# A graph attention kernel: table products on GpSimd, last two steps by groups, last stores on two queues

## The chip, the core and the metric

The kernel runs on one core of a Trainium2 chip. The core has TensorE (matrix products), VectorE, ScalarE and GpSimd (elementwise work), SyncE (which here only issues DMAs), and 16 DMA engines. Each engine works through its own instructions in order and waits on semaphores for the others. The metric is the device time of one execution in microseconds.

## What is computed

One graph attention layer over 4096 nodes with 128 features each, and a dense 4096 x 4096 adjacency matrix of int32:

```
h = maximum(layernorm(x), 0)
H = h @ W_w.T + W_b
e = (H @ a_src)[:, None] + (H @ a_dst)[None, :] + a_b
e = where(adj == 0, -inf, e)
e = where(e >= 0, e, 0.2 * e)
out = x + softmax(e, axis=1) @ H
```

The score of a pair is s_i + t_j, so its exponential is a product of a factor of the row and one of the column on either side of the leaky threshold. The kernel uses that: it needs no exponential per pair, only two masks per pair (edge and sign positive: "high"; edge and sign negative: "low") and two tables of weighted columns of H.

## The kernel before

**Tables.** `BD` holds, for each of 32 column tiles of 128 nodes, the rows of H (with a column of ones, `PAD` = 129) times the column's factor, once for the positive and once for the negative side, each split into a float16 high part (`[.., 0, :]`) and a float16 remainder (`[.., 1, :]`). A table c stands for four tiles (K = 4), so there are eight tables (C = 8). Table c is made in three parts: `products(c)`, two VectorE multiplications of 128x516 into `prod` (a ring of three, in the memory of `xn`; line 642); `tables_hi(c)` on ScalarE, which rounds to float16 (line 383); `tables_lo(c)` on VectorE, which subtracts (line 681) and adds one to `D_ready`.

**Supersteps and steps.** The 4096 output rows are taken in eight supersteps of 512 rows. A superstep has eight steps c, one for each table. In a step TensorE makes 32 matmuls (four groups g of 128 rows, four tiles k, high and low mask; lines 965 and 967) that accumulate in eight PSUM banks: group g high in bank g, low in bank 4 + g. The masks of a step are made in slot c % 4 of `lo_mask` and `hi_mask`: the signs of s_i + t_j for the four tiles, some by ScalarE (line 367), the others by VectorE (line 625), then `masks_of` on VectorE (lines 633 and 636), which combines them with the edges and adds one to `masks_ready`. `ACT_SIGNS` and `BUILD_SIGNS` say how many of the four signs ScalarE makes in even and odd steps.

**Adjacency.** A superstep's adjacency is 8 halves of 1 MB. SyncE loads the half for partitions 0 to 63 and GpSimd's queue for 64 to 127, two DMAs each (lines 239 and 841), into a ring of four slots `raw`. ScalarE converts a half to bytes (`bytes_of`, line 405, which adds one to `raw_converted`; only then may the load four halves on start), and VectorE transposes it (`turn`, line 492). That happens one superstep ahead. The first twelve halves are loaded before the loop: 0 to 3 in `raw`, 4 to 7 in `early`, which lies in the memory of `BD` and has to be converted before a table is written over it, 8 to 11 in `raw` again. Of the first eight, VectorE converts those in `DVE_HALVES` (line 575), ScalarE the others (line 314).

**Superstep 0** also makes tables 1 to 7, one per step. TensorE starts step c when the mask of step c is there; VectorE's order in such a step is signs, a transposed half, `products(c + 2)`, `tables_lo(c)`, masks.

**The end of a superstep.** For each group ScalarE evicts the high bank with a scale (`ga`, line 418), VectorE adds the scaled low bank (`acc`, line 696, in the last superstep line 749). Then the sum of both float16 parts, a reciprocal and a product (`tot`, `attn`); GpSimd adds the residual x (line 866), SyncE stores 512 rows in four DMAs of 64 KB (line 258). In the last superstep `finish` does this group by group (lines 743 to 758). The order on every engine is written out by hand.

## Time and profile before

| | us |
|---|---|
| three runs | 309.28, 309.57 (median), 312.71 |
| the profiled execution | 310.32 |
| its span | 308.7 |
| TensorE busy in it | 267.8 |
| VectorE busy | 270.7 |
| ScalarE busy | 230.6 |
| GpSimd busy | 92.8 |

The profiled execution's time is 1.6 us over its span, and 0.75 us over the median. Matmuls are pipelined: busy time of TensorE is the union of matmuls that overlap, and 32 matmuls of a step start 0.11 us apart where nothing holds them. GpSimd's busy time contains the issuing of its DMAs.

### The profile page before, as it was taken

Reading aid. Unit: us, or ns where it says so; the run is one execution under the profiler, and the core shown is the slowest. Engines: PE = TensorE matmul, PEld = TensorE weight load, DVE = VectorE, ACT = ScalarE, POOL = GpSimd, SP = SyncE. Lnnn points to the kernel's source line nnn. Section 1 sums busy time; section 2 is a strip of 40 time slices with the busy share of each in tenths; the row PEclk is TensorE's granted clock in tenths of the full one; section 3 lists DMA queues with packets and bytes.
Section 4 is the critical chain, followed back from the end, with each engine's and each line's share of the span. In section 5 each row is a group of like instructions: output and inputs, shape, how many; then the busy total and the mean of one; then the engine's idle time right before and its main releaser. Section 6 shows DMA issues by size and latency. Waiting matters only on the chain. (4 is left out here: it accounts for less than half of the span.)

```text
span 308.7 us, 6898 instructions
## 1 busy us (share of the span) xinstructions
PE 267.8 (87%) x2230; PEld 225.3 (73%) x2230; DVE 270.7 (88%) x625; ACT 230.6 (75%) x246; POOL 92.8 (30%) x164
## 2 busy tenths in 40 slices
PE   0689674959889898999999899999998899999991
PEld 0678352747678777888788788888887788888880
DVE  2988687999999789999997999999989999999914
ACT  3098646999989688997897979888978798663211
POOL 0914100122314226334642434253426130300202
PEclk9999977897999999999999999999999999999998
DMA  7999999599999999999999999999999996010101
GB/s 217 236 291 295 293 297 263 129 237 226 228 226 230 280 300 312 292 251 303 304 294 272 315 307 270 272 299 304 270 285 301 319 281 172 0 34 1 34 2 35
DMA packets 23454, 71.61 MB, mean 232 GB/s; under 512 B 4880, under 2 KB 5008, under 8 KB 23440
## 3 DMA queue, kind: packets, MB, share of 16 engines
q1 hardware_dynamic: 12560, 36.85, 44.2%
q0 software_dynamic: 10240, 33.56, 40.6%
q10 hardware_dynamic: 640, 1.05, 1.2%
q8 instruction: 4, 0.07, 0.1%
q14 instruction: 10, 0.08, 0.1%
HBM read 69.34 MB, written 2.10 MB: 231 GB/s over the span
## 5 line engine op out<-in xcount | busy, mean ns | idle before, releaser
L965 PE MATMUL ps<-BD,hi_mask 128*128 128x258 f16 x1024 | 233.8, 275 | 14.9 <-DVE hi_mask L636 10.7
L967 PE MATMUL ps<-BD,lo_mask 128*128 128x258 f16 x1024 | 233.9, 276 | 0.0
L965 PEld LDWEIGHTS ps<-BD,hi_mask 128*128 128x128 fp8e4 x1024 | 101.3, 99 | 35.8 <-issue 21.2
L841 POOL DMA_DIRECT2D raw<-in_adj x120 | 69.9, 585 | 165.0 <-ACT adj L405 141.3
L405 ACT ACTIVATE adj<-raw 128x2048 fp8e4<-128x2048 int32 x56 | 105.9, 1903 | 16.7 <-DMA raw<-in_adj 14.1
L967 PEld LDWEIGHTS ps<-BD,lo_mask 128*128 128x128 fp8e4 x1024 | 100.7, 98 | 15.7
L367 ACT ACTIVATE lo_mask<-s_bc,H 128x512 int8 (+1 forms) x103 | 82.0, 859 | 8.6 <-PE ps L967 8.6
L625 DVE TENSOR_SCALAR lo_mask<-s_bc,nt_col 128x512 uint8 (+1 forms) x153 | 71.0, 526 | 0.0
L492 DVE STREAM_TRANSPOSE AT<-adj 128x256 uint32<-128x256 uint32 x128 | 48.6, 417 | 5.7 <-ACT adj L405 3.9
L633 DVE SCALAR_TENSOR_TENSOR lo_mask<-AT,lo_mask 128x512 uint32<-128x512 uint32 x64 | 44.6, 697 | 6.0 <-ACT lo_mask L367 5.2
L636 DVE SCALAR_TENSOR_TENSOR hi_mask<-AT,lo_mask 128x512 uint32<-128x512 uint32 x64 | 45.0, 703 | 2.2
L418 ACT ACTIVATE ga<-ps,AC_col 128x258 f32<-128x258 f32 x32 | 15.2, 475 | 24.2 <-PE ps L967 24.2
L866 POOL TENSOR_TENSOR res<-attn,x_sb 128x128 f32<-128x128 f32 x32 | 18.7, 611 | 46.6 <-DVE attn L732 17.1
L901 PE MATMUL ps<-AT,w_src_bc 128*128 128x512 f32 x16 | 9.9, 727 | 4.5 <-ACT s_bc L337 3.6
L696 DVE SCALAR_TENSOR_TENSOR acc<-ps,AC_col,ga 128x258 f32<-128x258 f32 x28 | 11.9, 476 | 0.2 <-ACT ga L418 0.2
L504 DVE BATCH_NORM_STATS2 stats<-x_sb 128x6 f32<-128x128 f32 x32 | 6.9, 277 | 4.8 <-DMA x_sb<-in_x 4.8
L926 PEld LDWEIGHTS ps<-w_aug,AT 128*128 128x128 f32 x64 | 8.0, 191 | 3.1 <-ACT AT L332 1.6
L681 DVE TENSOR_TENSOR BD<-xn,BD 128x1032 f16<-128x1032 f32 x8 | 9.7, 1216 | 0.6 <-issue 0.6
L642 DVE TENSOR_TENSOR xn<-H,BD_col 128x516 f32<-128x516 f32 x16 | 10.1, 676 | 0.0
L926 PE MATMUL ps<-w_aug,AT 128*128 128x130 f32 x64 | 8.6, 278 | 1.3 <-ACT AT L332 1.3
L383 ACT ACTIVATE BD<-xn 128x1032 f16<-128x1032 f32 x8 | 8.6, 1073 | 1.4 <-DVE xn L642 1.4
L887 PE MATMUL ps<-small,Ws 128*128 128x128 f32 x1 | 0.4, 448 | 10.6 <-DVE bias_bc L531 10.6
(95 smaller groups left out, 111.7 us busy)
## 6 DMA issues: line engine op xcount, KB each, us to landing
raw<-in_adj SPq DMA_DIRECT2D x120, 256.0 KB, 8.9
raw<-in_adj POOLq DMA_DIRECT2D x120, 256.0 KB, 9.6
BD<-in_adj SPq DMA_DIRECT2D x8, 256.0 KB, 21.5
BD<-in_adj POOLq DMA_DIRECT2D x8, 256.0 KB, 24.8
out<-res SPq DMA_DIRECT2D x32, 64.0 KB, 8.1
x_sb<-in_x ACTq DMA_DIRECT2D x8, 128.0 KB, 4.7
x_sb<-in_x SPq DMA_DIRECT2D x8, 128.0 KB, 4.9
small<-in_weights SPq DMA_DIRECT2D x1, 132.5 KB, 3.5
```

Source lines behind the costliest of these rows:

```text
L367: last = nc.scalar.activation(signs[:, k], s_bc[:, bass.ds(ss * 512, 512)], ACT.Sign, bias=H[:, K * c + k, T_:T_ + 1])
L405: nc.scalar.activation(adj8[:, r % RING, :], raw[:, r % RING].rearrange("p s j -> p (s j)"), ACT.Sign, saturate=False).then_inc(raw_conver ...
L418: nc.scalar.activation(ga[:, k, :], ps[:, k, 0:2 * PAD], ACT.Copy, scale=AC_col[:, 0, bass.ds(4 * m + k, 1)]).then_inc(ga_ready, 1)
L492: last = V.transpose(at_v[:, parity, r // 2, 2 * (r % 2) + i], adj8[:, r % RING, 1024 * i:1024 * i + 1024].bitcast(u32) .rearrange("p (c b ...
L625: last = V.tensor_scalar(signs[:, k], s_bc[:, bass.ds(ss * 512, 512)], nt_col[:, K * c + k:K * c + k + 1], ONE8, ALU.is_lt, ALU.mult)
L633: V.scalar_tensor_tensor(out=lo_mask[:, r % RING], in0=adjT, scalar=EDGE, in1=lo_mask[:, r % RING], op0=ALU.bitwise_and, op1=ALU.bitwise_a ...
L636: V.scalar_tensor_tensor(out=hi_mask[:, r % RING], in0=adjT, scalar=EDGE, in1=lo_mask[:, r % RING], op0=ALU.bitwise_and, op1=ALU.bitwise_x ...
L841: pool.dma_start(home[B * q:B * q + B, h % RING], adj_q[c, k, pair, q]).then_inc(landed[h % RING], 16)
L866: nc.gpsimd.tensor_tensor(res[:, k, :], attn[:, k, :], x_sb[:, bass.ds(4 * m + k, 1), :].rearrange("p o f -> p (o f)"), ALU.add).then_inc( ...
L926: last = T.matmul(ps[:, 2 + i % 3, a * (F + 2):(a + 1) * (F + 2)], hT[:, P * t:P * t + P], w_aug[:], start=True, stop=True)
L965: T.matmul(ps[:, g, 0:2 * PAD], his[:, k, P * g:P * g + P], tables[:, K * c + k, 0], start=first, stop=final)
L967: last = T.matmul(ps[:, 4 + g, 0:2 * PAD], los[:, k, P * g:P * g + P], tables[:, K * c + k, 1], start=first, stop=final)
```

## The change

It has these parts. (1) The products of tables 1 to 7 are made by GpSimd (`prod_by_pool` tells of them): tables 1 and 2 right after the column factors, tables 3 to 7 each behind one of its loads and behind `D_ready` of the table that used the slot before. Product 0 stays on VectorE. (2) `early` lies at the end of `BD`'s memory, so that high table c waits only for the early half that its memory overlaps; half 6 is converted by ScalarE and half 7 by VectorE; low table 0 comes before the first mask. (3) In the build ScalarE makes two of four signs in every step (before: two in even, three in odd steps), and those of step 0 and 1 ahead of the loop. (4) TensorE runs seven supersteps in its loop and writes out the eighth; there the last two steps are taken together, group by group, all eight high matmuls of a group and then all eight low ones, with semaphores `last_hi` and `last_lo` after each. ScalarE evicts a group's high bank on `last_hi`, VectorE adds the low bank on `last_lo`. (5) In the last superstep VectorE adds the residual. (6) The last superstep's rows are stored in pairs of row groups: the first pair by SyncE in four DMAs, the second by SyncE and ScalarE's queue in two each.

```diff
-    DVE_HALVES = (0, 2, 4, 6)
+    DVE_HALVES = (0, 2, 4, 7)
-    BUILD_SIGNS = (2, 3)
+    BUILD_SIGNS = (2, 2)
+    out_pairs = out.rearrange("(q c b e k) f -> c e q b (k f)", q=Q, c=C, b=B, e=2, k=2)
-        early = BD_words[:, 0:RING * 2048].rearrange("p (h i j) -> p h i j", h=RING, i=2)
+        early = BD_words[:, TILES * 2 * PAD - RING * 2048:TILES * 2 * PAD].rearrange("p (h i j) -> p h i j", h=RING, i=2)
...
 SyncE
-                for m in range(FULL + 1, C):
+                for m in range(FULL + 1, C - 1):
                     store(m)
+                for e in range(2):
+                    sp.wait_ge(res_ready, 4 * (C - 1) + (2 * e + 6))
+                    for q in (QUADRANTS, SP_PART)[e]:
+                        sp.dma_start(out_pairs[C - 1, e, q], res[B * q:B * q + B, 2 * e:2 * e + 2]
+                                     .rearrange("p k f -> p (k f)")).then_inc(res_stored, 16)
...
 ScalarE
             def tables_hi(c):
-                act.wait_ge(prod_ready, c + 1)
+                if c == 0:
+                    act.wait_ge(prod_ready, 1)
+                else:
+                    act.wait_ge(prod_by_pool, c)
+                act.wait_ge(*converted(RING + c // 2))
...
-                evict(C - 1)
+                for k in range(K):
+                    act.wait_ge(last_hi, k + 1)
+                    if k == 0:
+                        act.wait_ge(sums_read, C)
+                    nc.scalar.activation(ga[:, k, :], ps[:, k, 0:2 * PAD], ACT.Copy,
+                                         scale=AC_col[:, 0, 4 * (C - 1) + k:4 * (C - 1) + k + 1]).then_inc(ga_ready, 1)
+                act.wait_ge(res_ready, 4 * C + 4)
+                for q in POOL_PART:
+                    act.dma_start(out_pairs[C - 1, 1, q], res[B * q:B * q + B, 2:4]
+                                  .rearrange("p k f -> p (k f)")).then_inc(res_stored, 16)
...
 VectorE
-            convert(6)
+            dve.wait_ge(BD_ready, 1)
+            products()
             turn_first(5)
-            dve.wait_ge(BD_ready, 1)
-            products(0)
             turn_first(6)
+            tables_lo(0)
+            convert(7)
             turn_first(7)
...
                     if build:
-                        if c + 2 < C:
-
-                            dve.wait_ge(D_ready, c)
-                            products(c + 2)
                         tables_lo(c)
...
+                        dve.wait_ge(attn_ready, 4 * m + (k + 1))
+                        V.tensor_tensor(res[:, k, :], attn[:, k, :], x_sb[:, 4 * m + k, :],
+                                        ALU.add).then_inc(res_ready, 1)
...
 GpSimd
+                def products(c):
+                    if c >= PRODS:
+                        pool.wait_ge(D_ready, c - PRODS + 1)
+                    for part in range(2):
+                        last = nc.gpsimd.tensor_tensor(
+                            prod[:, c % PRODS, part], H[:, K * c:K * c + K, 0:PAD],
+                            BD_col[:, part, K * c:K * c + K].unsqueeze(2).to_broadcast([P, K, PAD]), ALU.mult)
+                    last.then_inc(prod_by_pool, 1)
...
-                loads(0, EARLY, ADDED)
+                pool.wait_ge(BD_ready, 1)
+                products(1)
+                products(2)
+                for c in range(PRODS, C):
+                    loads(0, EARLY + c - PRODS, EARLY + c - PRODS + 1)
+                    products(c)
+                loads(0, EARLY + C - PRODS, ADDED)
...
 TensorE
+                pair = [(c, masks_for(C - 1, c)) for c in (C - 2, C - 1)]
+                for g in range(K):
+                    for part, done in ((0, last_hi), (1, last_lo)):
+                        for c, masks in pair:
+                            for k in range(K):
+                                last = T.matmul(ps[:, 4 * part + g, 0:2 * PAD], masks[part][:, k, P * g:P * g + P],
+                                                tables[:, K * c + k, part], start=False,
+                                                stop=c == C - 1 and k == K - 1)
+                        last.then_inc(done, 1)
```

On VectorE, from the flag's load to the masks of step 2, before (`xn<-H,BD_col` is a product, `BD<-xn,BD` a low table, `lo_mask<-s_bc,nt_col` a sign, `AT<-adj` a transposed half):

```order
L681 TENSOR_TENSOR BD<-xn,BD 128x8x129
L642 TENSOR_TENSOR xn<-H,BD_col 128x516 x4
L625 TENSOR_SCALAR lo_mask<-s_bc,nt_col 128x512
L642 TENSOR_TENSOR xn<-H,BD_col 128x516 x2
L681 TENSOR_TENSOR BD<-xn,BD 128x8x129
L633 SCALAR_TENSOR_TENSOR lo_mask<-AT,lo_mask 128x512
L636 SCALAR_TENSOR_TENSOR hi_mask<-AT,lo_mask 128x512
L492 STREAM_TRANSPOSE AT<-adj 128x8x32 x2
L625 TENSOR_SCALAR lo_mask<-s_bc,nt_col 128x512 x2
L642 TENSOR_TENSOR xn<-H,BD_col 128x516 x2
L681 TENSOR_TENSOR BD<-xn,BD 128x8x129
```

and now:

```order
L645 TENSOR_SCALAR lo_mask<-s_bc,nt_col 128x512 x2
L669 TENSOR_TENSOR BD<-xn,BD 128x8x129
L653 SCALAR_TENSOR_TENSOR lo_mask<-AT,lo_mask 128x512
L656 SCALAR_TENSOR_TENSOR hi_mask<-AT,lo_mask 128x512
L512 STREAM_TRANSPOSE AT<-adj 128x8x32 x2
L645 TENSOR_SCALAR lo_mask<-s_bc,nt_col 128x512 x2
L669 TENSOR_TENSOR BD<-xn,BD 128x8x129
```

The products are gone, low table 0 has moved ahead of this stretch, and step 1 has two signs.

On GpSimd, from the flag's load to the loop over supersteps, before:

```order
L853 TENSOR_LOAD flag
L853 ISA x2
L854 COMPARE_AND_BRANCH
L841 DMA raw<-in_adj 32x2x1024 x32
L872 UNCONDITIONAL_BRANCH
```

and now:

```order
L864 TENSOR_LOAD flag
L864 ISA x2
L865 COMPARE_AND_BRANCH
L877 ISA
L877 TENSOR_TENSOR xn<-H,BD_col 128x516 x4
L852 DMA raw<-in_adj 32x2x1024 x2
L877 TENSOR_TENSOR xn<-H,BD_col 128x516 x2
L852 DMA raw<-in_adj 32x2x1024 x2
```

Four products stand ahead of the first load, and then two products behind each of five loads.

On VectorE, one group of the last superstep's end, before (the second group's addition of the low bank comes ahead of the first group's last product):

```order
L749 SCALAR_TENSOR_TENSOR acc<-ps,AC_col,ga 128x258
L755 TENSOR_TENSOR tot<-acc 128x129
L758 RECIPROCAL tot<-tot 128x1
L749 SCALAR_TENSOR_TENSOR acc<-ps,AC_col,ga 128x258
L743 SCALAR_TENSOR_TENSOR attn<-tot,e_bc 128x128
```

and now:

```order
L759 SCALAR_TENSOR_TENSOR acc<-ps,AC_col,ga 128x258
L763 TENSOR_TENSOR tot<-acc 128x129
L766 RECIPROCAL tot<-tot 128x1
L768 SCALAR_TENSOR_TENSOR attn<-tot,e_bc 128x128
L772 TENSOR_TENSOR res<-attn,x_sb 128x128
```

A group is finished before the next begins, and the residual has come to this engine.

## Rows read from the trace of the kernel before

**Rows 1.** Busy time of each engine in two stretches; columns in the first row.

```profile
core 0: us, PE busy (x) PEld busy (x) DVE busy (x) ACT busy (x) POOL busy (x), PEclk, DMA share, GB/s
...
54.00:70.00 16.00, 12.15 (x95) 9.51 (x93) 15.47 (x28) 16.00 (x16) 3.58 (x7) 0.92 0.79 185
...
240.00:280.00 40.00, 39.34 (x352) 34.16 (x352) 38.51 (x84) 29.34 (x33) 6.17 (x10) 1.00 0.53 149
```

**Rows 2.** Timeline of TensorE in the build: start, length, what; idle before.

```profile
63.30 0.27 PE L965 MATMUL ps<-BD,hi_mask 128*128 128x258 f16 x1 [1.53 <-DVE hi_mask L636]
```

**Rows 3.** Timeline of VectorE from the first mask to the mask of step 7.

```profile
48.74 0.69 DVE L636 SCALAR_TENSOR_TENSOR hi_mask<-AT,lo_mask 128x512 uint32<-128x512 uint32 x1
50.02 1.23 DVE L681 TENSOR_TENSOR BD<-xn,BD 128x1032 f16<-128x1032 f32 x1 [0.59 <-issue]
...
54.01 1.28 DVE L642 TENSOR_TENSOR xn<-H,BD_col 128x516 f32<-128x516 f32 x2
55.22 1.22 DVE L681 TENSOR_TENSOR BD<-xn,BD 128x1032 f16<-128x1032 f32 x1
...
79.14 0.92 DVE L625 TENSOR_SCALAR lo_mask<-s_bc,nt_col 128x512 uint8<-128x512 f32 x2
79.94 0.76 DVE L492 STREAM_TRANSPOSE AT<-adj 128x256 uint32<-128x256 uint32 x2
...
86.23 0.69 DVE L636 SCALAR_TENSOR_TENSOR hi_mask<-AT,lo_mask 128x512 uint32<-128x512 uint32 x1
```

**Rows 4.** Timeline of all engines in the prologue.

```profile
41.73 1.23 DVE L575 TENSOR_SCALAR adj<-BD 128x2048 uint8<-128x2048 int32 x1 [0.31 <-issue]
...
45.27 1.91 ACT L314 ACTIVATE adj<-BD 128x2048 fp8e4<-128x2048 int32 x1 [3.94 <-issue]
...
51.95 0.37 PE L965 MATMUL ps<-BD,hi_mask 128*128 128x258 f16 x1 [1.46 <-DVE BD L681]
```

**Rows 5.** Timeline at two residual additions of GpSimd; then line 492, ns min/median/max.

```profile
147.66 2.88 POOL L866 TENSOR_TENSOR res<-attn,x_sb 128x128 f32<-128x128 f32 x4
...
148.19 0.83 DVE L636 SCALAR_TENSOR_TENSOR hi_mask<-AT,lo_mask 128x512 uint32<-128x512 uint32 x1
148.95 1.92 DVE L625 TENSOR_SCALAR lo_mask<-s_bc,nt_col 128x512 uint8 x3
...
236.79 1.69 POOL L866 TENSOR_TENSOR res<-attn,x_sb 128x128 f32<-128x128 f32 x4
...
237.06 1.98 DVE L633 SCALAR_TENSOR_TENSOR lo_mask<-AT,lo_mask 128x512 uint32<-128x512 uint32 x1
...
L492 DVE STREAM_TRANSPOSE AT<-adj x128: 390/416/449, 24.0 to 266.4; 128x256 uint32<-128x256 uint32 x128
```

**Rows 6.** Timeline of GpSimd: a fill of one column at the start.

```profile
0.42 0.10 POOL L1018 MEMSET const-float32-1.0<- 128x1 f32 x1
```

**Rows 7.** First conversion after the build's start; ScalarE's waits: us, times, longest.

```profile
55.69 1.88 ACT L405 ACTIVATE adj<-raw 128x2048 fp8e4<-128x2048 int32 x1
...
ACT adj L405 <- DMA raw<-in_adj: 14.1, 14, 2.2
```

**Rows 8.** Timeline of the tail.

```profile
299.76 0.49 DVE L749 SCALAR_TENSOR_TENSOR acc<-ps,AC_col,ga 128x258 f32<-128x258 f32 x1 [6.53 <-ACT ga L418]
...
301.84 0.47 ACT L418 ACTIVATE ga<-ps,AC_col 128x258 f32<-128x258 f32 x1 [0.42 <-PE ps L967]
...
302.79 0.47 DVE L749 SCALAR_TENSOR_TENSOR acc<-ps,AC_col,ga 128x258 f32<-128x258 f32 x1
...
303.95 0.35 DVE L743 SCALAR_TENSOR_TENSOR attn<-tot,e_bc 128x128 f32<-128x128 f32 x1
304.38 0.45 POOL L866 TENSOR_TENSOR res<-attn,x_sb 128x128 f32<-128x128 f32 x1 [0.34 <-DVE attn L743]
304.86 1.72 SPq L258 DMA_DIRECT2D out<-res  x4
```

**Rows 9.** Page, costliest groups: matmuls that project to H; busy, mean ns.

```profile
L926 PE MATMUL ps<-w_aug,AT 128*128 128x130 f32 x64 | 8.6, 278 | 1.3 <-ACT AT L332 1.3
```

More of the change, by code:

```diff
@@ L877, in _ @@
                 nc.gpsimd.drain()
-                for m in range(FULL + 1, C):
+                for m in range(FULL + 1, C - 1):
                     residual(m)
@@ new lines, in _ @@
+                with pe.Fori(0, C - 1) as ss:
+                    for c in range(C):
+                        step(ss, c)
+                for c in range(C - 2):
+                    step(C - 1, c)
+                pair = [(c, masks_for(C - 1, c)) for c in (C - 2, C - 1)]
+                for g in range(K):
+                    for part, done in ((0, last_hi), (1, last_lo)):
+                        for c, masks in pair:
+                            for k in range(K):
+                                last = T.matmul(ps[:, 4 * part + g, 0:2 * PAD], masks[part][:, k, P * g:P * g + P],
+                                                tables[:, K * c + k, part], start=False,
+                                                stop=c == C - 1 and k == K - 1)
+                        last.then_inc(done, 1)
```

93 lines of the change are left out of this document (44 added, 49 removed).

## The prediction

> **What bounds the kernel now.** I read the span cut into stretches first. From 240 to 280 us TensorE is busy 39.3 of 40 us; in 54 to 70 it is busy 12.2 of 16 us while VectorE is busy 15.5 and ScalarE all 16 [rows 1]. So there are two regimes: late, TensorE with its 3.6 us a step; early, in the steps that also build the tables (superstep 0, here "the build"), the engines that feed it. What TensorE waits for there is the high mask of the step, line 636 on VectorE [rows 2]. The timeline of VectorE shows the build in full: the mask of step 0 is done at 49.43, that of step 7 at 86.92 (start plus length), and between them hardly a gap [rows 3]. That is 37.5 us for seven steps, 5.4 us each, against 3.6 us that TensorE needs. After the build each superstep repeats itself: a load may start only when ScalarE has converted the half that lies in its slot, so the loads move with the steps, and ScalarE's waits for loads are 14.1 us in all [rows 7]. I therefore carry a shift of the mask of step 7 one for one to the end. The tail is VectorE, GpSimd, and four stores in a row on SyncE [rows 8].
>
> **VectorE's own work in the build.** Taken away are the products of tables 1 to 7: a pair takes 1.21 us from its start to the next instruction's [rows 3], 7 x 1.21 = 8.5 us. The low table 0, 1.2 us, goes ahead of the first mask. Added is one sign in each odd step, since ScalarE now makes two and not three: two signs take 0.80 us [rows 3], so 4 x 0.40 = 1.6 us. 37.5 - 8.5 - 1.2 + 1.6 = 29.4 us from mask 0 to mask 7, if nothing disturbs it. Transposes, masks and low tables keep their number.
>
> **The reordered prologue.** Today ScalarE converts the last half from 45.27 to 47.18 and only then makes high table 0, VectorE makes low table 0 from 50.02 [rows 3], and TensorE begins at 51.95 [rows 4]. In the changed order ScalarE converts half 6 (there at 41.7, when VectorE takes it today; 1.9 us, to 43.6), makes high table 0 to 44.7; VectorE makes low table 0 (1.2) to 45.9, converts half 7 (1.2, its data there at 45.27) to 47.1, turns it (0.8) and makes mask 0 (1.4): 49.4, what it is today. TensorE can start step 0 some 2.4 us sooner, but what it lacks next is mask 1, so I take nothing for that. That TensorE's granted clock dips in the build (0.92 on average in 54 to 70 us, 1.00 later [rows 1]) costs nothing for the same reason. The early halves moved to the end of the table's memory serve to let table 0 go ahead; no instruction costs more by it.
>
> **What GpSimd's products do to VectorE.** This is the term that decides. GpSimd has time: today it is busy 3.6 of 16 us in 54 to 70 us [rows 1]. But the trace shows that the two engines exclude each other. Four residual additions of 128x128 take 2.88 us when VectorE works beside them, and 1.69 us in another place; beside the 2.88 us a high mask takes 0.83 us where it takes 0.69 alone, and three signs take 1.92 us, where two alone take 0.92 [rows 3, 5]; in turn, one addition and one sign per 0.61 us. In the other place the additions ran without pause, and the low mask started beside them took 1.98 us, 1.29 more than it takes alone: 0.32 per addition. Transposes pay nothing: all 128 lie between 0.39 and 0.45 us [rows 5]. So an addition shuts VectorE's two-tensor and sign instructions out for 0.32 us, of which the gap between two instructions hides 0.15 (a sign pays 0.20 more, a mask 0.14).
>
> A product has 516 elements, not 128. By elements alone it shuts out for 4.03 x 0.32 = 1.29 us; if 0.10 of the 0.32 us is a fixed part (all that a fill of one column takes GpSimd [rows 6]), for 0.99 us. I take the middle, 1.15, less 0.15 hidden: 1.0 us for an instruction that hits. There are 14. The ten of tables 3 to 7 fall into the build, where of 4.2 us per step 0.7 is transposes: 10 x 0.83 x 1.0 = 8.3 us. The four of tables 1 and 2 run from 42 to 49 us, where VectorE also waits for conversions: half, 2.0 us. Together 10.3 us. Mask 7: 49.4 + 29.4 + 10.3 = 89.1 us against 86.9, **2.2 us later**. Bounds: nothing at all (GpSimd's pauses swallow it), or 14 x 1.29 = 18.1 us with nothing hidden, as beside the run of four additions.
>
> The Trainium skill (SBUF — State Buffer, section "SBUF: two separate sides") says that VectorE and GpSimd share a pair of ports under an exclusive lock, held for a whole instruction, against VectorE's instructions with two SBUF inputs or in a two-port mode; the trace agrees, and the untouched transposes fit too. Its page GPSIMD Engine Reference, section 3.1, gives 4.5 us for a GpSimd addition of 2048 elements, 2.2 ns each; an estimate from that is 1.13 us per product, and with it the mask would be 89.0 us. It also advises VectorE for elementwise work of two inputs, which speaks against this change.
>
> **GpSimd and its loads.** Its queue gets product 3 behind load 12, and so on to product 7. Behind a waiting product stand the loads of its half of the partitions; behind the product stand ScalarE's high table, then VectorE's low table and mask. Two products of 1.3 to 1.5 us and two issues of 0.5 each make 3.6 to 4.1 us a step, more with waits; it starts two tables ahead. This lies beside a VectorE step of 4.2 + 2 us, so I cost it at nothing; if VectorE lost nothing, it would set the step at 4.1, the same.
>
> **The tail.** Today the last matmul ends near 301.8, when ScalarE's last eviction begins; VectorE, a us behind, comes to the last group at 302.79, starts its last product at 303.95 (0.35), GpSimd adds from 304.38 to 304.83, and SyncE issues four stores from 304.86 for 1.72 us [rows 8]. Afterwards the last two steps are run group by group, 1.8 us each, high part first: ScalarE evicts the high part beside the low matmuls, and VectorE has 1.8 us for a chain of some 1.65. From 301.87: 0.9 to the last product (an estimate: today's 1.16 less the product of the group before, which is slipped in and shows for some 0.26), 0.35, and 0.35 again for the addition, of the same size, on VectorE: residual done at 303.5, not 304.83, **1.3 us**. Of the four last stores two go on ScalarE's queue: 0.86 us of issue, not 1.72, **0.9 us**. Together 2.2 us. The pair needs the last mask 3.6 us sooner; VectorE stood idle 6.5 us before its first eviction there [rows 8]. Consecutive matmuls into one bank, new here, are known from the projection to H: 64 of 278 ns fill only 8.6 us, so they overlap [rows 9]. TensorE's code is now unrolled behind its loop; the nearest row is VectorE's idle 0.59 us at its branch [rows 3], so 0 to 0.6 us, taken as 0; it would be late in full, since TensorE sets the pace there.
>
> **Sum.** Against the profiled execution (310.32 us): +2.2 - 2.2 = 0. The median shown is 309.57, 0.75 lower; forecast **309.6 us**, no change. I call 2% (6.2 us) the least that a measurement of this kernel tells from no change.
>
> **Rivals.**
> - *The two engines hardly collide.* Then the mask of step 7 comes at 49.4 + 29.4 = 78.8, 8.1 us sooner. The loads cannot follow wholly: the first conversion of the next superstep today starts at 55.69 [rows 7] and would start near 51, and from there loads set the pace. Between 4.7 and 8.1 I take 6: 309.6 - 6 - 2.2 = **301.4 us**. For it: the additions that ran while VectorE transposed cost nothing. Against it: every other addition in the trace cost VectorE time.
> - *Half of it.* Products mostly meet transposes and waits for semaphores: 5 us lost, mask 7 at 83.8: -3.1 - 2.2, **304.3 us**.
> - *GpSimd holds on, slower than before.* Its two products stand back to back like the four additions that locked the low mask out; if each costs VectorE the full 1.29 us plus what a broadcast operand adds, all 14 cost over 18 us: mask 7 at 96.9, +10.0 - 2.2: **317.4 us**. It decides from 16.5 us lost on (+8.4 - 2.2 is 2%). For it: the 1.98 us mask; against it: in most episodes the engines took turns.
> - *The tail does not do what it says*: VectorE's chain per group takes over 1.8 us and trails; then only the stores gain, 0.9 us: 310.9 us. I hold it within the main case.
>
> **How the numbers follow.** Main case, 6 to 14 us lost, 305.3 to 313.3 us: 0.53, forecast 309.6. Half: 0.17. No collision: 0.20. Holding on or worse than 14: 0.10. The range 301.5 to 314 leaves out about half of "no collision" and most of the last. Under 303.4: 0.19 of the rival and 0.02 of the half case, 0.21. Over 315.8: 0.08. Within 2%: 0.71.
>
> **What the new profile would show.** Product rows on GpSimd with 1.3 to 1.5 us at least, longer beside VectorE; high masks and signs in the build at up to 1.7 us each, transposes still 0.42; mask 7 ending near 89; step period after the build unchanged; the end of the last matmul 4.7 us, not 6.9, before the end of the span. If masks keep 0.69 us beside the products, the lock term is wrong and 301 us is right. If TensorE shows a gap as it leaves its loop, the fetch of its code was no nothing.

## The result, and the profile after

| | us |
|---|---|
| before, 14 runs | 311.23 median (309.28 to 314.12) |
| changed, 14 runs | 308.03 median (304.14 to 310.03) |
| ratio | 0.9883, 95% interval 0.9853 to 0.9913 |
| forecast | 309.6, no change |
| the changed kernel's profiled execution | 308.33, its span 306.7 |

The changed kernel is 1.2% faster, about 3.6 us (2.7 to 4.6 by the interval). That is less than 2%, but no change lies well outside the interval. The median of the three runs shown before the prediction, 309.57, is 1.7 us under that of the fourteen. Some executions of every kernel here run slow: medians are over all executions, a ratio is over the fast ones alone and so need not be the ratio of the two medians beside it, and the profiles of late_loads and early_again are of slow executions and are left out of the table below.

First the page of the changed kernel: instructions, busy time and mean ns, idle time before them and what ended it. Then the two windows that answer to [rows 1].

```profile
span 306.7 us, 6888 instructions
...
L993 PE MATMUL ps<-BD,hi_mask 128*128 128x258 f16 x992 | 224.5, 274 | 21.3 <-DVE hi_mask L656 13.3
...
L512 DVE STREAM_TRANSPOSE AT<-adj 128x256 uint32<-128x256 uint32 x128 | 48.5, 417 | 3.3 <-ACT adj L417 2.4
...
L877 POOL TENSOR_TENSOR xn<-H,BD_col 128x516 f32<-128x516 f32 x14 | 18.2, 1318 | 14.0 <-issue 8.8
```

```profile
54.00:70.00 16.00, 10.24 (x88) 8.26 (x86) 15.83 (x19) 13.49 (x13) 12.26 (x14) 0.99 1.04 252
240.00:280.00 40.00, 39.25 (x349) 33.96 (x350) 38.58 (x84) 30.01 (x34) 7.41 (x12) 1.00 0.54 150
```

The early regime is still VectorE's: it is busy 15.8 of 16 us, but its instructions, 28 before with the products included, are now 19. GpSimd went from 3.6 to 12.3 us busy. TensorE did less in this window than before (88 matmuls, not 95), and in the late window nearly the same (349 and 352, of which a trace can lack a few). So the products left VectorE and VectorE got no further for it.

Between these two windows lies a third, which the prediction did not read. The columns are those of [rows 1]; the kernel before comes first, then the changed one.

```profile
110.00:240.00 130.00, 124.61 (x1103) 106.84 (x1101) 123.10 (x270) 111.66 (x106) 53.85 (x91) 1.00 1.03 291
110.00:240.00 130.00, 124.50 (x1101) 106.56 (x1098) 125.07 (x270) 110.90 (x104) 50.38 (x90) 1.00 1.03 292
```

Here the DMA engines are busy all the time (share 1.03, 291 and 292 GB/s). From 240 us on, in the window that the prediction did read, the share is 0.53 and 0.54, because the last loads land at 261.4 and 261.5 us.

VectorE in the build of the changed kernel, timeline (start, length, what, idle before). It answers to [rows 3].

```profile
46.24 2.06 DVE L595 TENSOR_SCALAR adj<-BD 128x2048 uint8<-128x2048 int32 x1
...
49.87 0.69 DVE L656 SCALAR_TENSOR_TENSOR hi_mask<-AT,lo_mask 128x512 uint32<-128x512 uint32 x1
51.17 0.92 DVE L645 TENSOR_SCALAR lo_mask<-s_bc,nt_col 128x512 uint8<-128x512 f32 x2 [0.60 <-issue]
51.98 1.22 DVE L669 TENSOR_TENSOR BD<-xn,BD 128x1032 f16<-128x1032 f32 x1
53.23 2.68 DVE L653 SCALAR_TENSOR_TENSOR lo_mask<-AT,lo_mask 128x512 uint32<-128x512 uint32 x1
55.94 3.09 DVE L656 SCALAR_TENSOR_TENSOR hi_mask<-AT,lo_mask 128x512 uint32<-128x512 uint32 x1
58.96 0.76 DVE L512 STREAM_TRANSPOSE AT<-adj 128x256 uint32<-128x256 uint32 x2
...
61.67 0.69 DVE L653 SCALAR_TENSOR_TENSOR lo_mask<-AT,lo_mask 128x512 uint32<-128x512 uint32 x1
...
68.05 1.42 DVE L656 SCALAR_TENSOR_TENSOR hi_mask<-AT,lo_mask 128x512 uint32<-128x512 uint32 x1
69.39 1.78 DVE L645 TENSOR_SCALAR lo_mask<-s_bc,nt_col 128x512 uint8<-128x512 f32 x2
...
87.44 0.69 DVE L656 SCALAR_TENSOR_TENSOR hi_mask<-AT,lo_mask 128x512 uint32<-128x512 uint32 x1
```

GpSimd in the same stretch, timeline of the changed kernel.

```profile
42.17 5.05 POOL L877 TENSOR_TENSOR xn<-H,BD_col 128x516 f32<-128x516 f32 x4 [8.75 <-issue]
...
53.29 2.06 POOL L877 TENSOR_TENSOR xn<-H,BD_col 128x516 f32<-128x516 f32 x2
55.29 1.11 POOL L852 DMA_DIRECT2D raw<-in_adj  x2
56.42 2.06 POOL L877 TENSOR_TENSOR xn<-H,BD_col 128x516 f32<-128x516 f32 x2
...
61.72 3.00 POOL L877 TENSOR_TENSOR xn<-H,BD_col 128x516 f32<-128x516 f32 x2 [2.06 <-DVE BD L669]
...
67.37 3.00 POOL L877 TENSOR_TENSOR xn<-H,BD_col 128x516 f32<-128x516 f32 x2 [1.59 <-DVE BD L669]
```

Laid side by side, the two views show every loss. The mask at 53.23 stands still while two products run from 53.29 (2.06 us); it takes 2.68 us, not 0.69. The next, at 55.94, stands still through the products from 56.42: 3.09 us. From 61.72 on the engines take turns: two products in 3.00 us, and a mask of 1.42 and two signs of 1.78 us beside them, 0.73 and 0.86 more than alone. A pair of transposes keeps its 0.75 to 0.77 us. Added up from mask 0 to mask 7, VectorE loses 1.99 + 2.40 + 3 x 0.73 + 0.20 + 2 x 0.86 = 8.5 us. Ahead of mask 0 it loses 0.83 (the conversion at 46.24 took 2.06 where it takes 1.23) and 0.35, 1.2 us.

The two long episodes are not the same in every execution. after_again repeats them (2.62 and 3.09 us). build_only, whose engines run the same build in the same order, has 1.42 us for either mask and then one sign of 2.30 us, and its build is 1.0 us shorter.

ScalarE, timeline of the changed kernel; the first conversion for the next superstep answers to 55.69 in [rows 7].

```profile
49.98 1.88 ACT L417 ACTIVATE adj<-raw 128x2048 fp8e4<-128x2048 int32 x1
51.77 1.06 ACT L397 ACTIVATE BD<-xn 128x1032 f16<-128x1032 f32 x1
...
70.41 1.08 ACT L397 ACTIVATE BD<-xn 128x1032 f16<-128x1032 f32 x1 [1.31 <-POOL xn L877]
```

It begins 5.7 us sooner. ScalarE now waits for products, 0.76, 0.85, 1.31 and 1.31 us; VectorE shows no idle time for it in the build.

The tail of the changed kernel, timeline; it answers to [rows 8].

```profile
300.26 0.49 DVE L759 SCALAR_TENSOR_TENSOR acc<-ps,AC_col,ga 128x258 f32<-128x258 f32 x1
...
301.07 0.48 ACT L474 ACTIVATE ga<-ps,AC_col 128x258 f32<-128x258 f32 x1 [1.29 <-PE ps L1011]
...
302.03 0.49 DVE L759 SCALAR_TENSOR_TENSOR acc<-ps,AC_col,ga 128x258 f32<-128x258 f32 x1
302.55 0.29 DVE L763 TENSOR_TENSOR tot<-acc 128x129 f32<-128x129 f32 x1
302.88 0.16 DVE L766 RECIPROCAL tot<-tot 128x1 f32<-128x1 f32 x1
303.08 0.35 DVE L768 SCALAR_TENSOR_TENSOR attn<-tot,e_bc 128x128 f32<-128x128 f32 x1
303.46 0.29 DVE L772 TENSOR_TENSOR res<-attn,x_sb 128x128 f32<-128x128 f32 x1
303.79 0.85 ACTq L478 DMA_DIRECT2D out<-res  x2
```

VectorE's chain for a group is 1.73 to 1.77 us, as TensorE's group, so the last group begins right behind the last matmul, and the engine that used to trail by a microsecond no longer does. Two issues on either queue, 0.85 us together, stand where SyncE had four in 1.72.

**One table for what follows.** Each profiled execution is cut at four events. "Mask" is the end of line 636 (656 after) for that step.

| kernel | mask 0 | to mask 7 | to last matmul | to the end | span |
|---|---|---|---|---|---|
| before | 49.4 | 37.5 | 214.8 | 6.9 | 308.7 |
| before_again | 47.7 | 37.5 | 218.0 | 6.9 | 310.1 |
| tail_only | 49.8 | 37.6 | 214.0 | 4.8 | 306.1 |
| groups_only | 48.5 | 37.5 | 215.2 | 6.0 | 307.1 |
| stores_only | 49.5 | 37.6 | 216.0 | 7.7 | 310.7 |
| idle_products | 49.1 | 45.1 | 214.5 | 6.9 | 315.6 |
| early_bytes | 48.2 | 37.9 | 214.8 | 6.9 | 307.9 |
| after | 50.6 | 37.6 | 213.8 | 4.7 | 306.7 |
| after_again | 49.5 | 37.5 | 215.8 | 4.7 | 307.5 |
| build_only | 50.3 | 36.5 | 214.8 | 6.9 | 308.5 |
| prologue_only | 48.1 | 35.8 | 211.7 | 6.9 | 302.6 |
| prologue_again | 48.7 | 35.9 | 213.8 | 6.9 | 305.3 |
| products_vector | 49.1 | 35.8 | 214.1 | 4.7 | 303.8 |
| two_by_pool | 50.9 | 33.5 | 214.4 | 4.7 | 303.4 |
| three_signs | 51.0 | 32.3 | 212.9 | 4.7 | 301.0 |
| three_early | 50.8 | 32.3 | 214.8 | 4.7 | 302.7 |

"To mask 7" and "to the end" repeat within 0.1 us for one and the same order of work, with the one exception just named (36.5 in build_only, 37.6 and 37.5 in the changed kernel), and tell single edits apart. The other two vary by up to 1.7 and 3.2 us between two executions of the same kernel (47.7 and 49.4, 214.8 and 218.0): what changes there by less must be read from the timed ratios.

### The profile page after: what moved, and what is told of

It is laid out like the page before. It is cut to its first block and busy times, and to the rows that moved or that the text cites. A ratio compares the mean times of both kernels' runs of the same rounds, so it can differ in the third digit from the quotient of the medians.

```text
span 306.7 us, 6888 instructions
## 1 busy us (share of the span) xinstructions
PE 265.8 (87%) x2230; PEld 225.0 (73%) x2230; DVE 277.2 (90%) x618; ACT 228.8 (75%) x243; POOL 106.3 (35%) x174
## 5 line engine op out<-in xcount | busy, mean ns | idle before, releaser
L993 PE MATMUL ps<-BD,hi_mask 128*128 128x258 f16 x992 | 224.5, 274 | 21.3 <-DVE hi_mask L656 13.3
L995 PE MATMUL ps<-BD,lo_mask 128*128 128x258 f16 x992 | 224.5, 275 | 0.0
L993 PEld LDWEIGHTS ps<-BD,hi_mask 128*128 128x128 fp8e4 x992 | 97.6, 98 | 41.0 <-issue 27.4
L995 PEld LDWEIGHTS ps<-BD,lo_mask 128*128 128x128 fp8e4 x992 | 97.0, 98 | 14.7
L375 ACT ACTIVATE lo_mask<-s_bc,H 128x512 int8 (+1 forms) x100 | 79.9, 856 | 9.9 <-PE ps L995 9.9
L645 DVE TENSOR_SCALAR lo_mask<-s_bc,nt_col 128x512 uint8 (+1 forms) x156 | 75.3, 547 | 0.6 <-issue 0.6
L653 DVE SCALAR_TENSOR_TENSOR lo_mask<-AT,lo_mask 128x512 uint32<-128x512 uint32 x64 | 48.3, 754 | 4.3 <-ACT lo_mask L375 3.4
L512 DVE STREAM_TRANSPOSE AT<-adj 128x256 uint32<-128x256 uint32 x128 | 48.5, 417 | 3.3 <-ACT adj L417 2.4
L656 DVE SCALAR_TENSOR_TENSOR hi_mask<-AT,lo_mask 128x512 uint32<-128x512 uint32 x64 | 49.3, 770 | 2.2
L887 POOL TENSOR_TENSOR res<-attn,x_sb 128x128 f32<-128x128 f32 x28 | 15.6, 585 | 32.1 <-DVE attn L748 17.3
L877 POOL TENSOR_TENSOR xn<-H,BD_col 128x516 f32<-128x516 f32 x14 | 18.2, 1318 | 14.0 <-issue 8.8
L474 ACT ACTIVATE ga<-ps,AC_col 128x258 f32<-128x258 f32 x4 | 1.9, 477 | 10.2 <-PE ps L1011 10.2
```

Source lines behind the costliest of these rows:

```text
L375: last = nc.scalar.activation(signs[:, k], s_bc[:, bass.ds(ss * 512, 512)], ACT.Sign, bias=H[:, K * c + k, T_:T_ + 1])
L512: last = V.transpose(at_v[:, parity, r // 2, 2 * (r % 2) + i], adj8[:, r % RING, 1024 * i:1024 * i + 1024].bitcast(u32) .rearrange("p (c b ...
L645: last = V.tensor_scalar(signs[:, k], s_bc[:, bass.ds(ss * 512, 512)], nt_col[:, K * c + k:K * c + k + 1], ONE8, ALU.is_lt, ALU.mult)
L653: V.scalar_tensor_tensor(out=lo_mask[:, r % RING], in0=adjT, scalar=EDGE, in1=lo_mask[:, r % RING], op0=ALU.bitwise_and, op1=ALU.bitwise_a ...
L656: V.scalar_tensor_tensor(out=hi_mask[:, r % RING], in0=adjT, scalar=EDGE, in1=lo_mask[:, r % RING], op0=ALU.bitwise_and, op1=ALU.bitwise_x ...
L877: last = nc.gpsimd.tensor_tensor(prod[:, c % PRODS, part], H[:, K * c:K * c + K, 0:PAD], BD_col[:, part, K * c:K * c + K].unsqueeze(2).to_ ...
```

## The experiments

The diffs are against the kernel before where nothing else is said; `...` stands for the parts that the section on the change shows. Ratios are against the kernel before on the same chip, with the 95% interval.

**tail_only: parts (4) to (6) of the change, nothing of the build.**

```diff
+                for k in range(K):
+                    act.wait_ge(last_hi, k + 1)
...
-                for m in range(FULL + 1, C):
-                    residual(m)
+                for m in range(FULL + 1, C - 1):
+                    residual(m)
```

> The kernel before with parts 4 to 6 of the change alone (last two steps by groups, residual on VectorE, last stores in pairs on two queues); products and prologue as before. Measured for the whole change: 3.6 us faster (ratio 0.988). Theory A, the sum of the prediction with the tail term kept: the tail gives 2.2 us, so the ratio is 0.993, the last matmul ends 4.7 us before the span's end, and the mask of step 7 stays at 86.9. Rival: the tail gives all of it, ratio 0.988, with TensorE's last matmul earlier too, because the unrolled last superstep saves time at its entry.

Measured: 308.67 against 311.80, ratio 0.9942 (0.9892 to 0.9991). From the last matmul to the end it is 4.8 us, not 6.9: the tail gives 2.2 us (6.93 less 4.76), as worked out.

**build_only: parts (1) to (3), the tail as before.**

```diff
+                pool.wait_ge(BD_ready, 1)
+                products(1)
+                products(2)
...
```

> The changed kernel with its tail undone (parts 1 to 3 alone: products on GpSimd, prologue order, two signs per step). Theory A: the mask of step 7 is 1.2 us later than before, as in the changed kernel's profile (88.1), and that is carried to the end or swallowed: ratio 1.000 to 1.004. Rival: the loads of the next superstep start 5 us sooner (first conversion at 50.0, not 55.7), so that later supersteps wait less, and this is worth the 1.4 us that the tail doesn't explain: ratio 0.995.

Measured: 310.82 against 311.80, ratio 1.002 (0.9962 to 1.0077). Build and prologue together are worth nothing that can be seen: the interval reaches from a gain of 1.2 us to a loss of 2.4. Mask 7 ends at 86.7, where 88.1 was expected. That says nothing of the parts in it, and the next runs split them.

**products_vector: the changed kernel with the products of tables 1 to 7 back on VectorE** (and three signs by ScalarE in odd steps). Against the changed kernel:

```diff
-    BUILD_SIGNS = (2, 2)
+    BUILD_SIGNS = (2, 3)
...
+                        if c + 2 < C and c + 2 > 0:
+                            dve.wait_ge(D_ready, c)
+                            products(c + 2)
...
-                pool.wait_ge(BD_ready, 1)
-                products(1)
-                products(2)
```

> The changed kernel with the products of tables 1 to 7 back on VectorE at their old places and two and three signs on ScalarE; the prologue's order and the tail stay. Theory A (GpSimd's products shut VectorE out for about as long as they save it): mask of step 0 at 49.4, mask of step 7 at 49.4 + 37.5 - 1.2 = 85.7, 2.4 us sooner than in the changed kernel; ratio to before 0.985 to 0.990, at least as good as the changed kernel. Rival (moving the products is what pays): mask of step 7 no sooner than 88, ratio 0.993 or above.

Measured: 305.37 against 311.80, ratio 0.9845 (0.9765 to 0.9926). Without the edit that names the change, the kernel is at least as good as with it (0.9883; the intervals overlap), and its build is 1.7 us shorter (35.8 against 37.5).

**two_by_pool: products 1 and 2 on GpSimd, 3 to 7 on VectorE.** Against products_vector:

```diff
-                        if c + 2 < C and c + 2 > 0:
+                        if c + 2 < C and c + 2 > 2:
...
-                products(1)
-                products(2)
...
+                pool.wait_ge(BD_ready, 1)
+                products(1)
+                products(2)
```

> As products_vector, but the products of tables 1 and 2 stay on GpSimd, which makes them from 42 to 47 us, where VectorE partly waits. Theory A: mask of step 0 at 50.6 as in the changed kernel, and 2.4 us of products less on VectorE in the build: mask of step 7 at 50.6 + 37.5 - 1.2 - 2.4 = 84.5; ratio to before 0.983 to 0.988, the best of these. Rival (the time of the build doesn't reach the end, because later supersteps take it up): the same ratio as tail_only, whatever the mask of step 7 does.

Measured: 305.12 against 311.80, ratio 0.9843 (0.9766 to 0.9920). Two tables' products on GpSimd take 2.4 us from the build (33.5), and mask 0 comes later (50.9 against 49.1).

**after_again: the changed kernel beside the next three.**

> The changed kernel once more, beside the others of this call on one chip. Its parts measured 0.994 (tail) and 1.002 (products and prologue), which make 0.996; the whole had 0.988 in its first measurement. Theory A (the parts add up): 0.991 to 0.997. Rival (the parts help each other): 0.985 to 0.990 again.

Measured: 307.38 against 313.08, ratio 0.988 (0.9805 to 0.9956); build 37.5 (37.6 in its first profile), tail 4.7. The whole repeats, and the expected sum of the parts misses: tail (0.9942) and build (1.002) measured apart make 0.996, some 2.5 us more than the whole takes. The intervals of the two parts are wide enough to leave that open, so it is not shown that the parts help each other.

**groups_only: the last two steps by groups, residual and stores as before.** TensorE's and ScalarE's part of the tail, and on VectorE one line:

```diff
                         dve.wait_ge(ga_ready, 4 * m + (k + 1))
+                        dve.wait_ge(last_lo, k + 1)
```

> The kernel before with part 4 alone: last two steps by groups, high matmuls first; the residual stays on GpSimd, the last stores on SyncE in four. By the prediction's working: VectorE starts the last group at once and not 1.0 us late, but product, GpSimd's addition and four stores (1.72 us) follow as before: 1.0 us gained, last matmul to end of span 5.9 us. Rival: GpSimd's and the stores' part is all that pays, 0 to 0.3 us gained.

Measured: 309.53 against 313.08, ratio 0.9927 (0.9875 to 0.9979); 6.0 us from the last matmul to the end, 0.9 less than before, which the interval of the ratio just holds.

**idle_products: GpSimd makes ten multiplications that nobody needs**, of the changed kernel's size and at its places (tables 3 to 7, each product into a spare piece of memory), while VectorE keeps its own.

```diff
+                for c in range(3, C):
+                    loads(0, EARLY + c - 3, EARLY + c - 2)
+                    pool.wait_ge(D_ready, c - 2)
+                    for part in range(2):
+                        nc.gpsimd.tensor_tensor(spare, H[:, K * c:K * c + K, 0:PAD],
+                                                BD_col[:, part, K * c:K * c + K].unsqueeze(2).to_broadcast([P, K, PAD]),
+                                                ALU.mult).then_inc(spare_done, 1)
+                        pool.wait_ge(spare_done, 2 * (c - 3) + part + 1)
```

> The kernel before, with ten multiplications of a table's size more on GpSimd in the build, at the places of the changed kernel's products 3 to 7, into spare memory that nobody reads; VectorE keeps its own products. It leaves nothing out. Theory A (GpSimd shuts VectorE out): each costs VectorE 0.7 to 1.0 us, mask of step 7 at 94 to 97 and the whole 7 to 10 us slower, masks beside the multiplications 1.4 us or more. Rival (in the changed kernel the build was late because tables waited for GpSimd): nobody waits for these, so the mask of step 7 stays at 87 to 88.

Measured: 317.12 against 313.08, ratio 1.0194 (1.0097 to 1.0290). VectorE, timeline of this kernel:

```profile
63.57 1.42 DVE L635 SCALAR_TENSOR_TENSOR lo_mask<-AT,lo_mask 128x512 uint32<-128x512 uint32 x1
65.02 1.42 DVE L638 SCALAR_TENSOR_TENSOR hi_mask<-AT,lo_mask 128x512 uint32<-128x512 uint32 x1
66.36 0.76 DVE L494 STREAM_TRANSPOSE AT<-adj 128x256 uint32<-128x256 uint32 x2
67.05 1.67 DVE L627 TENSOR_SCALAR lo_mask<-s_bc,nt_col 128x512 uint8<-128x512 f32 x1
```

The two engines share no data here, and still both masks double and one sign takes 1.67 us, while the transposes between them keep their time. The build is 45.1 us, 7.6 longer for ten multiplications: **0.76 us for each**. Nothing but GpSimd's instructions and their waits was added, and VectorE stands idle in the build for 0.6 us (0.9 before), so the collision is shown by itself. The whole is 6 us slower, a little under the 7 to 10 expected.

**three_signs: two_by_pool with three signs by ScalarE in every step of the build** but step 0. Against two_by_pool:

```diff
-    BUILD_SIGNS = (2, 3)
+    BUILD_SIGNS = (3, 3)
```

> As two_by_pool, with three signs on ScalarE in every step of the build after step 0 (there two and three). VectorE saves three signs of 0.4 us, ScalarE works 0.7 us more in three steps and had pauses of 0.2 to 0.5 us before its tables. Theory A (VectorE sets the pace of the build, all time saved there reaches the end): mask of step 7 at 83.2, 1.2 us sooner than in two_by_pool; ratio to before 0.980 to 0.985. Rival (ScalarE becomes the bound): mask of step 7 at 84.4 or later, ratio as two_by_pool, 0.984 or above.

Measured: 304.82 against 313.08, ratio 0.9814 (0.9739 to 0.9890); build 32.3 us.

**prologue_only: part (2) and the signs of step 1 ahead, products on VectorE, tail as before.**

```diff
-            convert(6)
-            turn_first(5)
             dve.wait_ge(BD_ready, 1)
-            products(0)
+            products()
+            turn_first(5)
             turn_first(6)
+            tables_lo(0)
+            convert(7)
...
-                signs_of(1, 1, 0, BUILD_SIGNS[1])
-                bytes_of(0, 0)
                 signs_of(2, 2, 0, BUILD_SIGNS[0])
+                bytes_of(0, 0)
```

> The kernel before with part 2 and the earlier signs of steps 0 and 1 alone (low table 0 ahead of the first mask, early halves at the end of the tables' memory, half 6 on ScalarE and half 7 on VectorE); products on VectorE, tail as before. products_vector has this and the tail and measured 0.9845; the tail alone 0.994. Theory A (the prologue's order pays, by the mask of step 7 and one for one): mask of step 7 at 84.9 as there, 2.0 us sooner, ratio 0.988 to 0.994. Rival (it pays only together with the shorter tail): 0.997 or above.

Measured: 306.72 against 310.67, ratio 0.9894 (0.9843 to 0.9945); mask 7 ends at 83.9.

**early_bytes: one exchange on ScalarE**, the first conversion of the next superstep ahead of high table 1.

```diff
                 act.wait_ge(AC_ready, 1)
+                bytes_of(0, 0)
                 tables_hi(1)
                 signs_of(1, 1, 0, BUILD_SIGNS[1])
-                bytes_of(0, 0)
```

> The kernel before with one exchange on ScalarE: the first conversion of the next superstep comes before high table 1 and the three signs of step 1, so that load 12 starts near 53 and not 57.6; all else as before. High table 1 comes 0.5 us later and low table 1 didn't wait for it. Theory A (only the mask of step 7 is carried to the end): mask of step 7 at 87, ratio 0.998 to 1.002. Rival B (earlier loads spare later supersteps waits, which would explain why the changed kernel gained more than tail and mask account for): last mask 1 us or more sooner against the mask of step 7, ratio 0.992 to 0.997.

Measured: 309.06 against 310.67, ratio 0.9935 (0.9896 to 0.9973). The build is 0.4 us longer and the kernel is faster. The first conversion starts at 50.87, not 55.69.

**stores_only: residual on VectorE and stores in pairs, without the groups** (parts (5) and (6)).

```diff
-                    scale(K - 1)
...
+                        V.tensor_tensor(res[:, k, :], attn[:, k, :], x_sb[:, 4 * m + k, :],
+                                        ALU.add).then_inc(res_ready, 1)
```

> The kernel before with parts 5 and 6 alone: in the last superstep VectorE adds the residual, and the last rows are stored in pairs on two queues; the steps are not taken by groups. By the prediction's working: 0.9 us by two stores instead of four, and what the addition on VectorE changes; VectorE's chain per group is then 1.7 us against 0.9 us of TensorE, so it trails more: the last residual 3.6 us after the last group could start. Theory A: 0 to 1 us slower than before, last matmul to end of span 7 to 8 us. Rival: the stores pay all the same, span's end 6.0 us after the last matmul.

Measured: 311.47 against 310.67, ratio 1.0013 (0.9966 to 1.0059); 7.7 us from the last matmul to the end, 0.8 us **longer** than before. VectorE, timeline of this kernel:

```profile
304.41 0.48 DVE L752 SCALAR_TENSOR_TENSOR acc<-ps,AC_col,ga 128x258 f32<-128x258 f32 x1
...
306.04 0.48 DVE L752 SCALAR_TENSOR_TENSOR acc<-ps,AC_col,ga 128x258 f32<-128x258 f32 x1
```

TensorE leaves a group every 0.9 us there and the longer chain takes 1.63, so VectorE trails: the last group begins at 306.04, 3 us behind the last matmul.

**before_again: the kernel before, as a kernel of its own.**

> The kernel before, unchanged, for a second profile and its spread: masks 0 to 7 again 37.5 us apart if the build is as regular as it looks; the rest of the time from run to run is then in the prologue's loads and in the later supersteps.

Measured: 311.44 against 310.67, ratio 0.9996 (0.9955 to 1.0037). Its profile has mask 7 at 85.1 and is the longer by 1.4 us all the same.

**late_loads: prologue_only, with the loads from half 12 on held until six halves are converted**, one more than half 12 needs.

```diff
+                sp.wait_ge(raw_converted, 6)
                 loads(0, EARLY, STORED)
...
+                pool.wait_ge(raw_converted, 6)
                 loads(0, EARLY, ADDED)
```

> prologue_only, with one thing held back: the load of half 12 and all behind it wait for one conversion more, on both queues, so half 12 is asked for together with half 13. Conversions, masks and tables keep their order. Theory B (earlier loads spare later supersteps waits, 1.5 to 2 us): half 24 lands 1.3 us later against the mask of step 7 than in prologue_only (28.9 us behind it there), and the whole is 1 to 2 us slower than prologue_again. Theory A (loads follow, only the mask of step 7 counts): no difference to prologue_again beyond 0.5 us.

**prologue_again and early_again: prologue_only and early_bytes once more, beside it.**

> prologue_only unchanged, beside late_loads on one chip: ratio 0.989 again (0.984 to 0.995).

> early_bytes unchanged, a second measurement of the one exchange on ScalarE. Theory B: 0.991 to 0.997 again. Theory A, if the first 0.9935 was an accident: 0.998 to 1.002.

Measured against 311.98: late_loads 309.08, ratio 0.9888 (0.9846 to 0.9930); prologue_again 307.61, 0.9889 (0.9856 to 0.9921); early_again 310.95, 0.9963 (0.9936 to 0.9990). The gain of prologue_only and the smaller one of early_bytes are real. The held loads lose nothing that can be seen (0.9888 and 0.9889). Its profile shows that little was held: half 12 is asked for 26.9 us ahead of mask 7, not 29.6, half 13 0.9 us later, all others as in prologue_again. Half 19 then lands 9.2 us behind mask 7 (8.7 there), before ScalarE turns to it at 10.5. So this run was too weak to tell the two theories apart.

**three_early: three_signs with the first conversion ahead of the signs of step 2.**

```diff
-                signs_of(2, 2, 0, BUILD_SIGNS[0])
                 bytes_of(0, 0)
+                signs_of(2, 2, 0, BUILD_SIGNS[0])
```

> three_signs (ratio 0.9814), with the first conversion ahead of the three signs of step 2, so 2 us sooner. Theory B: another 0 to 1 us, ratio 0.977 to 0.981. Theory A: 0.981 as before.

Measured: 305.41 against 311.98, ratio 0.9821 (0.9777 to 0.9866), no better than three_signs.

## Why the prediction was wrong

**What bounds the kernel: right for the build, short for the rest.** VectorE sets the build, and its idle time in the changed build is 0.6 us. For the rest the prediction read 240 to 280 us, where the loads are ending, and found TensorE. From 110 to 240 us the DMA engines are full (share 1.03), and in all eighteen profiles the last matmul ends 39.8 to 41.0 us behind the landing of the last load.

**The ledger: right.** 37.5 - 8.5 - 1.2 + 1.6 = 29.4 us undisturbed. With the 8.5 us read off the timeline it makes 37.9; measured are 37.6 and 37.5, and 36.5 in build_only.

**The lock, in the build: right in size, by another composition.** "10 x 0.83 x 1.0 = 8.3 us": the timeline gives 8.5, and idle_products 7.6. So the five steps of the build got back with one hand what they lost with the other, and the three rivals that hang on the lock (no collision, half of it, holding on) are out: with the 1.2 us ahead of mask 0 the loss is 9.7 us, inside the main case's 6 to 14. But a hit costs 0.73 us in turns, not 1.0, and what made up for it is the one episode in which the masks did not get their turn (1.99 and 2.40 us). That episode is the rival "holds on" in small; it came once and not five times, and in build_only only in part. A product alone takes 1.03 us (2.06 for two), not "1.3 to 1.5 at least"; 1.5 is its time in turns. (The prediction's second sum, with 1.13 us per product, comes to 88.9, not 89.0.)

The Trainium skill (SBUF — State Buffer, section "SBUF: two separate sides") says that whichever of the two engines starts first keeps the shared ports for its whole instruction. The trace agrees on the collision, and STREAM_TRANSPOSE is outside it (417 ns mean, as before). On the order it agrees in some places and not in others. The mask at 61.67 began 0.05 us ahead of the product at 61.72 and kept its 0.69 us. The mask at 55.94 began 0.48 us ahead of the product at 56.42, and that at 53.23 0.06 us ahead of the one at 53.29, and both stood still through two products; the measurement decides. What differs is that GpSimd came from a wait in the first case and straight from two DMA issues in the others; whether that is the reason is not shown.

**TensorE's sooner start: right as far as it goes.** It starts at 51.05, not 51.95, since mask 0 is late, and lacks mask 1 next. It stands idle 21.3 us ahead of its high matmuls in the whole run (14.9 before), and the kernel is faster all the same.

**The lock, in the prologue: too large.** "half, 2.0 us" put mask 7 at 89.1. In the profile it is 88.1, in the two others with the same build 87.0 and 86.7, 87.3 in the mean. Five profiles with the old build and the old prologue (before, before_again, tail_only, groups_only, stores_only) have it at 86.5 in the mean. So +0.8 us, not +2.2: **1.4 us of the miss**, as far as three and five profiles tell, in which mask 0 varies by 1.7 us. The four products of the prologue cost VectorE 1.2 us, and mask 0 came 1.1 us later in the mean (50.1 against 49.0).

**The tail: right.** "4.7, not 6.9": 4.7. "It would be late in full" for TensorE's code outside its loop: no gap shows. Alone the groups give 0.9 us, and residual and paired stores alone lose 0.8; together they give 2.2. "VectorE has 1.8 us for a chain of some 1.65" was the condition, and stores_only shows what happens without it. The rival of the trailing chain was right as a mechanism, and the groups are what keeps it away.

**The step that failed.** Besides that mis-sized term it is the carrying of the shift. "I therefore carry a shift of the mask of step 7 one for one to the end", and with it that the reordered prologue was worth only what it did to the masks. Two kernels, each timed twice, speak against it. prologue_only has mask 7 at 83.9 and 84.5 in its two profiles and products_vector at 84.9, 2.0 us sooner than the five old profiles in the mean, but the two ratios of prologue_only give 3.3 and 3.5 us. early_bytes leaves the masks where they are and gives 2.0 and 1.2 us. And in the table the stretch from mask 7 to the last matmul is 214.0 us in the mean of the nine profiles with the new prologue, 215.6 in the five with the old one. What these have in common is that ScalarE makes its conversions for the next superstep sooner: the first one some 2 to 6 us sooner, and most of those behind it 1 to 8 us sooner against mask 7. I had read them as work of no consequence because TensorE waited for masks ([rows 2]) and not for it.

A part of the chain behind it can be read. Half 20 is asked for 6.3 us behind mask 7 in every profile. In the five old ones the loads ahead of it are still landing until 8.9 to 11.2 us behind mask 7; in the changed kernel and build_only, whose conversions came sooner, they are done by 3.8 to 5.2. ScalarE's conversion of half 20, before and changed:

```profile
103.39 1.91 ACT L405 ACTIVATE adj<-raw 128x2048 fp8e4<-128x2048 int32 x1 [1.91 <-DMA raw<-in_adj]
101.91 1.91 ACT L417 ACTIVATE adj<-raw 128x2048 fp8e4<-128x2048 int32 x1
```

That is 16.5 us behind mask 7 before and 13.8 after. In the five old profiles it is 16.5, 16.7, 16.0, 15.0 and 13.8, in the nine with the new prologue 13.7 to 14.6, in early_bytes 13.7. This conversion frees the slot of half 24, the first of the fourth superstep, which lands 29.7 us behind mask 7 in the mean of the old five (28.4 to 30.4) and 28.8 in that of the new nine (28.2 to 29.4). From about there on the DMA engines are full, so a delay there has nothing to be made good with; this I read from the rows and did not test. It is 0.9 us of the 1.2 to 2.0 that the exchange in early_bytes gave; one old profile, tail_only, has no delay there. In the rivals' section I had such a chain in hand ("the loads cannot follow wholly"), but used it only as a brake on a sooner mask, and not as a gain of its own.

In the changed kernel 2.2 us are left for it (3.6 less 2.2 for the tail, and 0.8 that the later mask cost). Half 24 accounts for 0.8 of them: it lands 28.9 us behind mask 7 in the mean of its three profiles with build_only's. The other 1.4 us are not shown, and build_only, where they should appear too, measured 1.002.

**The sum made again.** Mask 7 +0.8, the tail -2.2, the stretch between -0.8 by half 24 or -1.6 by the table: -2.2 to -3.0 us; measured -3.6 (-2.7 to -4.6). Besides, the forecast stood on the median of three runs, 309.57, which was 1.7 us under that of fourteen; with the same terms and that base it would have been 311.2, so the time of 308.03 flatters it.

**What stays open.** How the whole of the gain from sooner conversions comes about, and the last 1.4 us of the changed kernel. No run held the loads long enough to show by itself that they are the way. Between executions of one kernel the loads from half 24 to the last also take unequal time (144.3 and 147.7 us in the two profiles of the kernel before, 141.9 and 144.1 in those of prologue_only), and why they do is open.

**A version that beats both.** three_signs: the changed tail, the changed prologue, products of tables 1 and 2 on GpSimd while VectorE waits for conversions anyway, the others on VectorE, and three signs on ScalarE. Its page, and its window that answers to [rows 1]:

```profile
span 301.0 us, 6888 instructions
```

```profile
54.00:70.00 16.00, 14.28 (x118) 11.74 (x115) 15.76 (x28) 16.00 (x16) 4.62 (x9) 0.93 1.03 250
```

118 matmuls in the window in which the changed kernel has 88, VectorE again at 28 instructions, ScalarE full. 0.9814 (0.9739 to 0.9890) against 0.9883: the point estimates are 0.7% apart and the intervals overlap, but its build is 5.2 us shorter in the profile, and on the chip where both were timed side by side its median was 304.82 us, that of after_again 307.38.

## What to carry to other kernels

Moving elementwise work from VectorE to GpSimd paid here only where VectorE was partly idle (the products of tables 1 and 2): in the build a product costs VectorE 0.61 us when it makes it itself, and 0.76 us when GpSimd makes it beside VectorE's signs and masks. When a stage is bound by one engine, work of another engine that seems to have slack may still open the next stage: read what its completion releases (here the slots of the loads) before calling its place worth nothing. Read the bound of a long stage in its middle and not only at its end: here the DMA engines were full for 130 us ahead of the window that showed TensorE. And a shorter tail is worth what its slowest engine leaves over: take the step of the pace setter and the chain of the follower together, as one edit without the other lost 0.8 us.

## What the runs showed of the hardware

- A VectorE mask (two inputs, 0.69 us alone) stood still through two GpSimd products and took 2.68 us; the next took 3.09 us, with the end of two DMA issues of GpSimd at its beginning. I had taken turns for the rule. The issues by themselves do not hold a mask back: 276 masks in the eighteen profiles lie beside such an issue for more than 0.3 us and beside no arithmetic of GpSimd, and none takes over 0.70 us.
- In turns both engines pay: two products take 3.00 us instead of 2.06, and the mask beside them 1.42 instead of 0.69.
- VectorE's conversion from int32 to bytes (one input, 1.23 us) collides as well: 2.06 us beside the products. A transpose does not.
- The granted clock was 0.99 in 54 to 70 us of the changed kernel and 0.92 before, with TensorE busy less (10.2 against 12.2 us of 16). It cost or gave nothing here that could be seen, as TensorE waited for masks in both.
